# A graph kernel's opening joined into one block, and its first edge layer written out with label masks made by ScalarE

## The chip, the cores and the metric

The kernel runs on one NeuronCore of a Trainium2 chip. TensorE (PE) multiplies, VectorE (DVE), ScalarE (ACT) and GpSimd (POOL) do elementwise work, SyncE (SP) issues most DMAs, and POOL issues the indirect ones (gathers). The engines run their own programs in order and wait for one another on semaphores. The metric is the device time of one execution in microseconds (us); each kernel is run several times, and the median counts.

## The reference

Four blocks follow one another, each with a layer norm and a residual: a graph attention layer (8 heads of 32), a small mixture of experts, a second graph attention layer (4 heads of 64), a second mixture. There are 3125 nodes with 256 features and 50,000 edges, sorted by destination. The change concerns the norm and the first attention layer:

```python
h = (x @ W.T).reshape(N, H, F)                       # x is the normalised input
alpha = einsum('ehf,hf->eh', h[src], a_src) + einsum('ehf,hf->eh', h[dst], a_dst)
alpha = where(alpha >= 0, alpha, 0.2 * alpha)
exp_a = exp(alpha - segment_max(alpha, dst)[dst])
seg_sum = segment_sum(exp_a, dst)
agg = segment_sum(h[src] * (exp_a / max(seg_sum[dst], 1e-10))[:, :, None], dst) + bias
```

## The kernel before

Nodes lie in 25 windows of 128 (`WIN`), handled in rounds of five (`UNR`, `WROUNDS`). Edges lie in tiles of 128. A step is one tile seen from one window, so that all its edges are treated as if they ended in that window; there are 416 steps (`STEPS`), in 26 batches of 16 (`BATCH`, `BATCHES`).

`steps_of_edges` is a block of its own. SP loads the three edge lists and x, and stores them as rows in DRAM (`edge_rows`). DVE works out, from each tile's first and last window, which tile and window each step has (the `hit` matrices, summed by PE in 32 small matmuls, give `tile_i` and `win_i`). POOL gathers the tile of each step from `edge_rows`. From these rows DVE makes the label of every edge in its window (`rel`), the places where the destination changes (`cut`) and each step's first and last destination. SP writes the last as twelve single columns (`step_ends`, `step_win`), waits, and reads them back as rows; then it stores the labels (`step_rel`, `step_typ`) and the cuts, once per head (`step_cut8`, `step_cut4`). The block ends when all stores have landed.

`project_first` is the next block. It loads W and the two attention vectors, lets PE turn W and multiply it by the vectors, and goes through the windows in rounds: DVE takes the statistics of five windows (`Norm.on_vector`), ACT their square root, DVE normalises; per window PE turns the result (`ps_t`), ACT copies it (`xt`), PE multiplies (`ps_h`), ACT copies it out (`h`, `ad`), and SP stores the rows (`h_rows`), in two lots per round. At its end DVE splits the destination scores into three bf16 parts (`by_dst`).

`edges` with `L = FIRST` is the first edge layer. It runs in a hardware loop whose trip has three batches (a ring of three buffers, `R`), with a remainder behind it. In the trip of batch m, DVE also handles the scores of batch m + 1 and the masks of batch m + 2:

- POOL gathers one row of `h_rows` per edge, a step per instruction (line 848), and refills a buffer as its sums are done (`summed`).
- SP loads the labels of a batch broadcast to all 128 partitions, 512 KB (`load_rel`, line 810), and its cuts.
- DVE makes the mask `to_dst` (is this edge's destination node p?) with one comparison of 128x2048 (`masks`, line 873). PE multiplies it by `by_dst` (`look_first`, line 1134).
- DVE forms the scores (`scores_first`, lines 880 to 883), PE turns them, DVE scans for maxima (`step_maxima`), PE sorts these tips by head (`turn_tips`, line 1167), DVE carries the maximum across steps (`across_steps`, `fall` at line 936), ACT takes its exponential (`fall_factor`, line 1094), DVE puts that on a diagonal (`factors`, line 942), PE spreads it (`turn_context`), and DVE gets each edge's score less its maximum (`differences`), in between the adds of batch m. ACT takes the exponentials (`probabilities`, lines 1098 and 1100).
- Messages of a batch: DVE multiplies the rows of steps 0 to 7 by the probabilities (`values`, line 989), ACT those of steps 8 to 15 with 8 instructions per step (line 1089).
- DVE makes the one-hot matrices of the sums (`hot`, line 975), PE sums each step (line 1187) into one of six PSUM banks (`NB`), and DVE adds the bank to one of two accumulators (line 1005). A sum waits until its bank's earlier contents have been added.

The order on each engine is written out by hand in `period`. The second edge layer, `edges_second`, is written out without a loop already, and isn't changed.

Of the kernel before, what the change touches and what calls it, by code (L numbers as in the profile page):

```python
# [18 lines left out]
I32 = mybir.dt.int32  # L19
# [36 lines left out]
X_LOADS = 2  # L56
# [112 lines left out]
def steps_of_edges(nc, k, a):  # L169

    with ExitStack() as ctx:
        def sb(name, shape, dt=F32):
            return ctx.enter_context(nc.sbuf_tensor(name, shape, dt))

        def sem(name):
            return ctx.enter_context(nc.semaphore(name))

        tiles = sb("tiles", [TP, TC, 3, P], I32)
        ends_i = sb("ends_i", [TP, 2, TC], I32)
        ends_w = sb("ends_w", [TP, 2, TC])  # L180
        count = sb("count", [TP, TC])
        last_of = sb("last_of", [TP, TC])
        tril = sb("tril", [TP, TP])
        base = sb("base", [TP, TC])
        tot = sb("tot", [TP, TC])
        tile_g = sb("tile_g", [TP, TC, 2])
        iota_s = sb("iota_s", [TP, STEPS])
        hit = sb("hit", [TP, TC, STEPS])
        hit2 = sb("hit2", [TP, STEPS])
        step_no = sb("step_no", [SP, SC])  # L190
        tile_i = sb("tile_i", [SP, SC], I32)
        win_f = sb("win_f", [SP, SC])
        win_i = sb("win_i", [SP, SC], I32)
        win_x = sb("win_x", [SP, SC])
        rows = sb("rows", [SP, SC, 3, P], I32)
        rows_f = sb("rows_f", [SP, SC, 3, P])
        rel = sb("rel", [SP, SC, P])
        rel_b = sb("rel_b", [SP, SC, P], BF16)
        typ_b = sb("typ_b", [SP, SC, P], BF16)
        cut = sb("cut", [SP, SC, P + 4])  # L200
        ends_f = sb("ends_f", [SP, 2, SC])
        ends_r = sb("ends_r", [8, 2, STEPS])
        single = sb("single", [8, STEPS])
        ps_a = ctx.enter_context(nc.psum_tensor("ps_a", [P, 512], F32))
        ps_b = ctx.enter_context(nc.psum_tensor("ps_b", [P, 512], F32))
        ps_c = ctx.enter_context(nc.psum_tensor("ps_c", [P, 512], F32))

        ready = sem("pool_consts")
        pads = sem("tile_pads")
        loaded, all_loaded = k.loads_in, k.expect_loads(9)  # L210
        kept = sem("edges_kept")
        pe_done = sem("prep_pe")
        tile_ready = sem("tile_ready")
        gathered = sem("rows_gathered")
        stored = sem("prep_stored")
        reread = sem("ends_reread")
        block = ctx.enter_context(nc.Block())
        marks = {}

        FULL = E // P  # L220
        CL = TC - 1
        assert (FULL == CL * TP + TP - 2) and TP - 2 == 96

        @block.gpsimd
        def _(pool):

            pool.memset(tiles[96:TP, CL, 0, :], 4000).then_inc(pads, 1)
            pool.memset(tiles[96:TP, CL, 1:3, :], 0).then_inc(pads, 1)
            pool.wait_ge(pads, 2)
            pool.memset(tiles[96:97, CL, 0, :], NPAD - 1).then_inc(pads, 1)  # L230
            pool.wait_ge(pads, 3)

            pool.memset(k.x[:, WIN - 1, :], 0.0).then_inc(pads, 1)
            pool.wait_ge(pads, 4)
            c = Chain(pool, ready)
            pool.memset(k.win_row[:, STEPS:STEPS + BATCH], 0)
            pool.memset(k.ident[:, :], 0.0).then_inc(ready, 1)
            pool.memset(tril[:, :], 0.0).then_inc(ready, 1)
            pool.memset(k.ones[:, :], 1.0).then_inc(ready, 1)
            pool.memset(k.hsel8[:, :], 0.0).then_inc(ready, 1)  # L240
            pool.memset(k.hselT8[:, :], 0.0).then_inc(ready, 1)
            pool.memset(k.mask8[:, :], 1.0).then_inc(ready, 1)
            pool.memset(k.hsel4[:, :], 0.0).then_inc(ready, 1)
            pool.memset(k.hselT4[:, :], 0.0).then_inc(ready, 1)
            pool.memset(k.mask4[:, :], 1.0).then_inc(ready, 1)
            pool.memset(k.eps[:, :], EPS).then_inc(ready, 1)
            c.count = 10
            c.wait()
            pool.affine_select(out=k.ident[:, :], in_=k.ident[:, :], compare_op=ALU.not_equal, fill=1.0,
                               base=0, pattern=[[-1, P]], channel_multiplier=1).then_inc(ready, 1)  # L250

            pool.affine_select(out=tril[:, :], in_=tril[:, :], compare_op=ALU.is_ge, fill=1.0,
                               base=0, pattern=[[-1, TP]], channel_multiplier=1).then_inc(ready, 1)
            pool.iota(k.iota_row[:, :], pattern=[[1, P]], base=0, channel_multiplier=0,
                      allow_small_or_imprecise_dtypes=True).then_inc(ready, 1)
            pool.iota(k.iota_col[:, :], pattern=[[1, 1]], base=0, channel_multiplier=1,
                      allow_small_or_imprecise_dtypes=True).then_inc(ready, 1)
            pool.iota(iota_s[:, :], pattern=[[1, STEPS]], base=0, channel_multiplier=0,
                      allow_small_or_imprecise_dtypes=True).then_inc(ready, 1)
            pool.iota(step_no[:, :], pattern=[[SP, SC]], base=0, channel_multiplier=1,  # L260
                      allow_small_or_imprecise_dtypes=True).then_inc(ready, 1)
            pool.iota(tile_g[:, :, 0], pattern=[[TP, TC]], base=0, channel_multiplier=1,
                      allow_small_or_imprecise_dtypes=True).then_inc(ready, 1)
            c.count = 17
            for hsel, hselT, mask, H in ((k.hsel8, k.hselT8, k.mask8, H0), (k.hsel4, k.hselT4, k.mask4, H1)):
                c.wait()

                v = hselT[:, :].rearrange("h (s g) -> h s g", g=H)
                c.link(pool.affine_select(out=v, in_=v, compare_op=ALU.not_equal, fill=1.0, base=0,
                                          pattern=[[0, BATCH], [-1, H]], channel_multiplier=1))  # L270

                c.link(pool.affine_select(out=mask[:, :], in_=mask[:, :], compare_op=ALU.is_ge, fill=0.0,
                                          base=0, pattern=[[-H, BATCH]], channel_multiplier=1))
                c.link(pool.affine_select(out=mask[:, :], in_=mask[:, :], compare_op=ALU.is_ge, fill=0.0,
                                          base=H - 1, pattern=[[H, BATCH]], channel_multiplier=-1))
            marks["consts"] = c.count

            pool.wait_ge(kept, 16)
            pool.wait_ge(tile_ready, 1)
            for c4 in range(SC):  # L280
                pool.indirect_dma_start(out=rows[:, c4, :, :].rearrange("p a e -> p (a e)"), out_offset=None,
                                        in_=k.edge_rows[:, :],
                                        in_offset=bass.IndirectOffsetOnAxis(ap=tile_i[:, c4:c4 + 1], axis=0)
                                        ).then_inc(gathered, 16)

        @block.vector
        def _(v):
            c = k.chain_on(v)
            v.wait_ge(loaded, all_loaded)
            v.wait_ge(ready, marks["consts"])  # L290

            c.inc(v.tensor_single_scalar(ends_i[:, 0, :], tiles[:, :, 0, 0], 7, ALU.arith_shift_right))
            c.link(v.tensor_single_scalar(ends_i[:, 1, :], tiles[:, :, 0, P - 1], 7, ALU.arith_shift_right))
            c.link(v.tensor_copy(ends_w[:, :, :], ends_i[:, :, :]))
            c.link(v.scalar_tensor_tensor(out=count[:, :], in0=ends_w[:, 1, :], scalar=1.0,
                                          in1=ends_w[:, 0, :], op0=ALU.add, op1=ALU.subtract))
            marks["count"] = c.count

            v.wait_ge(pe_done, 1)
            c.link(v.tensor_copy(tot[:, :], ps_a[0:TP, 8:8 + TC]))  # L300
            c.link(v.tensor_copy(base[:, :], ps_a[0:TP, 0:TC]))
            for j in range(1, TC):
                c.link(v.tensor_tensor(base[:, j:TC], base[:, j:TC],
                                       tot[:, j - 1:j].to_broadcast([TP, TC - j]), ALU.add))
# [79 lines left out]
        def _(sp):  # L384
# [38 lines left out]
            sp.wait_ge(stored, 24 * 16)  # L423
            sp.wait_ge(reread, 32)


LOTS = ((0, 3), (3, UNR))


# [2566 lines left out]
```

## Time and profile before

| | us |
|---|---|
| median of 3 runs | 2138.39 |
| lowest and highest | 2134.63, 2140.31 |
| the profiled execution | 2136.79 |
| its span, first to last instruction | 2135.0 |
| opening, projection, first edge layer (stages of the span) | 64.8, 62.3, 596.3 |
| all that follows | 1411.6 |

| engine | busy us | share of the span |
|---|---|---|
| PE matmuls | 1434.3 | 67% |
| DVE | 1537.8 | 72% |
| ACT | 1159.2 | 54% |
| POOL | 1123.0 | 53% |

The shares are means over stages with different limits, so they don't tell what bounds a stage. In a timeline row, the first number is the start, the second the duration (of all instructions merged in the row), "xN" their count, and what stands in brackets is how long the engine had been idle before it and what ended that. PE's weight loads have rows of their own (PEld), and a DMA's issue is a row of the issuing queue (SPq).

### The profile page before, as it was taken

To read this page: it belongs to the slowest core of one execution; us is meant where nothing else is said; L and a number is where in the kernel's file an instruction comes from. 1 tells how busy PE (TensorE), PEld (TensorE's weight loads), DVE (VectorE), ACT (ScalarE), POOL (GpSimd) and SP (SyncE) were. 2 spreads that over 40 slices of the span, in tenths; PEclk is the share of its full clock that TensorE was granted. 3 is DMA by queue.
4 is the path that set the end of the run, shared out by engine and by line. 5 is a ranking of instruction groups with operands and counts; after the bars stand their busy time and mean duration, and the time that the engine had idled before them with its cause. 6 is when DMAs were issued, how large, how long until landed. Compare 5 with 4: busy or idle time off the path is not lost. (4 is left out here: it accounts for less than half of the span.)

```text
span 2135.0 us, 32345 instructions
## 1 busy us (share of the span) xinstructions
PE 1434.3 (67%) x7060; PEld 990.5 (46%) x7061; DVE 1537.8 (72%) x3957; ACT 1159.2 (54%) x4480; POOL 1123.0 (53%) x1162
## 2 busy tenths in 40 slices
PE   1535676767676427997866777777777778666076
PEld 1324444544444315775544555555555555354065
DVE  3346877887788881535867999989999999576233
ACT  0325666666667412322443777787777788632033
POOL 1047777777775300000437787777777785100455
PEclk9966777877777658998986988888888988775599
DMA  3344444444443008100467666666666664315464
GB/s 114 79 120 132 129 128 138 123 136 124 135 122 97 3 0 294 53 1 5 145 208 222 185 187 184 185 177 175 183 184 183 184 187 131 106 58 116 155 177 135
DMA packets 135501, 288.30 MB, mean 135 GB/s; under 512 B 24755, under 2 KB 66225, under 8 KB 135205
## 3 DMA queue, kind: packets, MB, share of 16 engines
q0 software_dynamic: 58192, 175.85, 29.1%
q1 hardware_dynamic: 77142, 110.63, 17.7%
q8 instruction: 55, 0.90, 0.2%
q14 instruction: 112, 0.92, 0.1%
HBM read 241.67 MB, written 48.86 MB: 136 GB/s over the span
## 5 line engine op out<-in xcount | busy, mean ns | idle before, releaser
L848 POOL DMA_INDIRECT e_rows<-h_rows,src_col x416 | 421.2, 1012 | 128.5 <-issue 116.5
L1395 POOL DMA_INDIRECT e_rows<-kv_rows,src_col x308 | 315.7, 1025 | 92.6 <-issue 49.3
L1187 PE MATMUL e_sum<-e_rows,e_of_dst 128*128 128x264 f32 x832 | 302.7, 516 | 88.2 <-DVE e_rows L989 81.6
L1089 ACT ACTIVATE e_rows<-e_rows 128x32 f32<-128x32 f32 x1664 | 357.7, 305 | 1.6 <-ACT e_rows L1100 0.2
L1611 ACT ACTIVATE e_rows<-e_rows 128x64 f32<-128x64 f32 x1232 | 313.2, 336 | 0.6
L1187 PEld LDWEIGHTS e_sum<-e_rows,e_of_dst 128*128 128x128 f32 x832 | 197.9, 255 | 145.2 <-issue 90.1
L1687 PE MATMUL e_query<-q,e_to_dst 128*128 x1248 | 214.3, 310 | 73.2 <-DVE e_prod L1447 72.5
L1725 PE MATMUL e_sum<-e_rows,e_of_dst 128*128 128x260 f32 x616 | 209.5, 470 | 14.4 <-DVE acc L1517 6.8
L1687 PEld LDWEIGHTS e_query<-q,e_to_dst 128*128 128x128 bf16 x1248 | 123.2, 104 | 128.8 <-issue 90.1
L1408 POOL TENSOR_TENSOR acc<-acc,e_taken 128x260 f32 x172 | 127.6, 742 | 48.2 <-DVE acc L1517 26.8
L1725 PEld LDWEIGHTS e_sum<-e_rows,e_of_dst 128*128 128x128 f32 x616 | 125.0, 227 | 40.3 <-ACT e_rows L1611 12.2
L1517 DVE TENSOR_TENSOR acc<-acc,e_sum 128x260 f32 x244 | 101.8, 417 | 57.1 <-PE e_sum L1725 29.1
L1453 DVE TENSOR_REDUCE e_scores<-e_prod 128x8 f32<-128x512 f32 x208 | 139.8, 672 | 0.0
L1395 POOL DMA_INDIRECT x<-kv_rows,src_col x108 | 110.1, 1019 | 31.8 <-issue 17.0
L1005 DVE TENSOR_TENSOR acc<-acc,e_sum 128x264 f32 x208 | 86.7, 417 | 44.1 <-PE e_sum L1187 41.3
L2222 POOL TENSOR_TENSOR xb<-acc,bo 128x1280 f32<-128x1280 f32 x3 | 7.4, 2470 | 197.3 <-DMA beta<-in_L_gnn_beta 197.3
L1611 ACT ACTIVATE x<-x 128x64 f32<-128x64 f32 x432 | 110.8, 336 | 0.2
L1441 DVE TENSOR_TENSOR e_rows<-e_rows,e_relation 128x512 f32<-128x512 f32 x154 | 104.4, 678 | 6.1 <-DMA e_rows<-kv_rows,src_col 5.4
L1680 PEld LDWEIGHTS e_relation<-rel,e_to_typ 64*128 64x128 bf16 x1248 | 54.4, 101 | 111.5 <-issue 88.8
L1680 PE MATMUL e_relation<-rel,e_to_typ 64*128 64x64 bf16 x1248 | 79.3, 202 | 36.0 <-issue 14.2
L1447 DVE TENSOR_TENSOR e_prod<-e_rows,e_query 128x512 f32<-128x512 f32 x154 | 103.4, 672 | 0.0
L2052 PE MATMUL ps_h<-xt,w 128*128 128x320 f32 x320 | 91.1, 445 | 3.9 <-ACT hid L2070 3.1
(403 smaller groups left out, 2926.1 us busy)
## 6 DMA issues: line engine op xcount, KB each, us to landing
sorted_rows<-zeros SPq DMA_DIRECT2D x1, 14560.0 KB
rows<-sorted_rows SPq DMA_DIRECT2D x56, 260.0 KB, 3.0
e_rel<-step_rel SPq DMA_DIRECT2D x27, 512.0 KB, 4.1
e_to_dst<-step_rel SPq DMA_DIRECT2D x26, 512.0 KB, 5.8
e_rows<-h_rows,src_col POOLq DMA_INDIRECT x416
e_to_typ<-step_typ SPq DMA_DIRECT2D x26, 256.0 KB, 8.3
e_rows<-kv_rows,src_col POOLq DMA_INDIRECT x308
kv_rows<-kv SPq DMA_DIRECT2D x5, 768.0 KB, 3.5
```

What stands on the lines that cost most here:

```text
L848: pool.indirect_dma_start(out=g[b][:, s, :], out_offset=None, in_=rows_of[:, :], in_offset=bass.IndirectOffsetOnAxis(ap=k.src_col[:, at + ...
L1089: ins = act.activation(x, x, ACT.Copy, scale=g[b][:, s, plo + h:plo + h + 1])
L1187: pe.matmul(psm[s % NB], of_dst[q % HOTS][:, s % GROUP, :], g[b][:, s, mlo:mhi], start=True, stop=True).then_inc(summed, 1)
L1395: pool.indirect_dma_start(out=rows_at(t, 1)[:, 0, :], out_offset=None, in_=k.kv_rows[:, :], in_offset=bass.IndirectOffsetOnAxis(ap=k.src_c ...
L1408: pool.tensor_tensor(acc[:, w[t % 8], :], acc[:, w[t % 8], :], taken[j % NS][:, :], ALU.add).then_inc(added, 1)
L1441: c.inc(v.tensor_tensor(keys, keys, ps_r[q % 2].unsqueeze(2).to_broadcast([P, QP, H, F]), ALU.add))
L1447: v.tensor_tensor(prod[q % 2][:, :, :], rows_at(m * BATCH + q * QP, QP)[:, :, 0:D], ps_q[q % 2][:, :, :], ALU.mult).then_inc(look_used, 1)
L1453: v.tensor_reduce(sc2[:, at, :], prod[q % 2][:, :, :].rearrange("p s (h f) -> p s h f", h=H), AX_X, ALU.add).then_inc(scored, 1)
L1611: ins = act.activation(x, x, ACT.Copy, scale=row[:, plo + h:plo + h + 1])
L1680: mm = pe.matmul(ps_r[q % 2][:, t, :], to_typ[b][:, s * P:(s + 1) * P], k.by_typ[:, j, :], start=(j == 0), stop=(j == 2))
L1687: mm = pe.matmul(ps_q[q % 2][:, t, :], to_dst[b][:, s * P:(s + 1) * P], k.by_dst[:, w[t], j, :], start=(j == 0), stop=(j == 2))
L1725: pe.matmul(psm[t % NB], of_dst[q][:, s % GROUP, :], rows_at(t, 1)[:, 0, plo:R1], start=True, stop=True).then_inc(summed, 1)
```

## The change

`steps_of_edges` and `project_first` become one block, `prepare_and_project`. SP loads W and the attention vectors (five DMAs) ahead of x, and x in five pieces, one per round. DVE's work is one written-out list that alternates steps of both (below). `xn` and `h` get two rounds of buffers; the rows of a round are stored among the cuts.

`edges` becomes `edges_first`, written out for the first layer alone, without a loop. The labels of a batch are loaded into one partition (4 KB). PE spreads each quarter of them to 128 partitions by a matmul with a row of ones (`spread_piece`, into a PSUM bank of its own, so `NB` is five). ACT takes the absolute difference of label and partition number per quarter (`apart_piece`), and then relu of one less that for the whole batch (`masks`): 1 where they are equal, 0 elsewhere. Each batch's first label comes from one load of all of them (`first_rel`). The mask on DVE and two small copies there go; the running maximum lies in one row for all steps (`run`). ACT reports each step's messages instead of each group's.

```diff
+        @block.vector          # prepare_and_project
+            ends_of_tiles()
+            tiles_of_steps()
+            attention_columns()
+            normalise(0)
+            windows_of_steps()
+            normalise(1)
+            rows_of_steps()
+            normalise(2)
+            columns_of_steps()
+            normalise(3)
+            normalise(4)
+            joins_of_steps()
+            split_destinations(0, 4 * UNR)
+            split_destinations(4 * UNR, WIN)
...
+        @block.scalar
+            act.wait_ge(wt, 1)
+            act.copy(wx[:, :, 0:D], ps_w[:, :, :]).then_inc(wxr, 1)
+            act.wait_ge(wt, 2)
+            act.copy(wx[:, :, D:RW], ps_v).then_inc(wxr, 1)
+            act.wait_ge(ready, CONSTS)
+            norm.on_scalar(act, 0, k.eps)
+            for w in range(WIN + 1):
+                if w < WIN:
+                    turn(w)
+                if w:
+                    take(w - 1)
+                if w % UNR == UNR - 2 and w // UNR + 1 < WROUNDS:
+                    norm.on_scalar(act, w // UNR + 1, k.eps)
...
+            store_rows(0)          # SP, after the twelve columns are issued
+            store_rows(1)
             sp.wait_ge(stored, 12 * 16)
...
+            store_cuts(H0, k.step_cut8)
+            store_rows(2)
+            store_cuts(H1, k.step_cut4)
+            store_rows(3)
+            store_rows(4)
             sp.wait_ge(stored, 24 * 16)
```

```diff
-            sp.dma_start(rel[b][:, :], k.step_rel[bass.ds(m * BATCH, BATCH), :].rearrange("s e -> (s e)")
-                         .partition_broadcast(P)).then_inc(rel_in[b], 16)
+            sp.dma_start(rel[m % 2][:, :], k.step_rel[m * BATCH:(m + 1) * BATCH, :].rearrange("(o s) e -> o (s e)", o=1)
+                         ).then_inc(rel_in[m % 2], 16)
...
-    NB = 6 if first else 3
+    NB = 5
+    ps_rel = ps("spread", [P, PIECE])
...
-            v.tensor_scalar(to_dst[b][:, :], rel[b][:, :], k.iota_col[:, 0:1], None, ALU.is_equal
-                            ).then_inc(masks_ready, 1)
...
+        def apart_piece(m, piece):          # ScalarE
+            act.wait_ge(spread, m * PIECES + piece + 1)
+            act.activation(apart[:, at], ps_rel[:, :], ACT.Abs, scale=-1.0, bias=k.iota_col[:, 0:1]
+                           ).then_inc(mask_parts, 1)
+        def masks(m):
+            act.wait_ge(mask_parts, m * (PIECES + 1) + PIECES)
+            act.activation(to_dst[m % R][:, :], apart[:, :], ACT.Relu, scale=-1.0, bias=k.ones[:, 0:1]
+                           ).then_inc(mask_parts, 1)
...
+        for m in range(LAST_BATCH):         # ScalarE
+            act.wait_ge(prob_in_rows, m + 1)
+            for piece in range(PIECES):
+                apart_piece(m + 2, piece)
+                values(m, [8 + piece])
+            masks(m + 2)
+            fall_factor(m + 1)
+            values(m, range(12, 16))
+            probabilities(m + 1)
...
+        def spread_piece(m, piece):         # TensorE
+            if m or piece:
+                pe.wait_ge(mask_parts, m * (PIECES + 1) + piece)
+            pe.matmul(ps_rel[:, :], ones_b[:, :], rel[m % 2][:, piece * PIECE:(piece + 1) * PIECE],
+                      start=True, stop=True).then_inc(spread, 1)
...
+        for m in range(LAST_BATCH):         # TensorE
+            spread_piece(m + 2, 0)
+            turn_scores(m + 1)
+            spread_piece(m + 2, 1)
+            sums(m, range(0, 2))
+            turn_tips(m + 1)
+            spread_piece(m + 2, 2)
+            sums(m, range(2, 5))
+            spread_piece(m + 2, 3)
+            sums(m, range(5, 8))
+            turn_context(m + 1)
+            sums(m, range(8, 10))
+            look_up(m + 2)
+            sums(m, range(10, 14))
+            turn_probabilities(m + 1)
+            sums(m, range(14, BATCH))
...
+        for m in range(LAST_BATCH):         # VectorE
+            scores(m + 1)
+            hot(m, 0)
+            w = load_windows(m)
+            rescale(m, w)
+            values(m, 0, 0)
+            values(m, 0, 1)
+            step_maxima(m + 1)
+            hot(m, 1)
+            values(m, 1, 0)
+            values(m, 1, 1)
+            across_steps(m + 1)
+            add(m, [0], w)
+            hot(m, 2)
+            add(m, [1], w)
+            factors(m + 1)
+            add(m, [2], w)
+            hot(m, 3)
+            add(m, [3], w)
+            add(m, range(4, 8), w)
+            differences(m + 1, w, [8, 9, 10])
+            add(m, range(11, BATCH), w)
```

## Rows read from the trace of the kernel before

**Rows 1.** Busy time by stage: stretch, its length, PE, PEld, DVE, ACT, POOL, PEclk, DMA, GB/s.

```profile
0.00:64.80 64.80, 8.40 (x46) 7.93 (x47) 17.00 (x49) 0.00 (x0) 9.22 (x36) 1.00 0.47 122
64.80:127.10 62.30, 43.41 (x162) 31.15 (x162) 22.37 (x99) 27.59 (x84) 0.53 (x3) 0.88 0.18 59
127.10:723.40 596.30, 383.50 (x1472) 264.05 (x1472) 465.99 (x1381) 376.84 (x1743) 421.52 (x421) 0.74 0.43 122
```

**Rows 2.** Timeline of the opening: tile numbers, gathered rows, the twelve columns, their return.

```profile
20.77 0.16 DVE L321 CAST tile_i<-ps_b 104x4 int32<-104x4 f32 x1 [5.87 <-PE ps_b L371]
...
29.26 0.96 DVE L330 CAST rows_f<-rows 104x1536 f32<-104x1536 int32 x1 [7.39 <-DMA rows<-edge_rows,tile_i]
...
30.52 3.24 SPq L405 DMA_DIRECT2D step_ends<-ends_f  x8
...
45.36 0.26 SPq L411 DMA_DIRECT2D ends_r<-step_ends  x1
```

**Rows 3.** Busy time while the cuts are stored.

```profile
47.70:62.70 15.00, 0.00 (x0) 0.00 (x0) 4.20 (x6) 0.00 (x0) 0.00 (x0) 1.00 0.86 179
```

**Rows 4.** Timeline of the projection.

```profile
69.82 1.65 PE L617 MATMUL ps_a<-ablk,w 128*128 128x16 f32 x7
...
71.72 1.28 ACT L468 ACT_TABLE_LOAD   x1
...
73.57 1.71 DVE L471 TENSOR_SCALAR xn<-x,ln_mv,ln_rstd 128x256 f32<-128x256 f32 x5
...
83.63 1.70 DVE L471 TENSOR_SCALAR xn<-x,ln_mv,ln_rstd 128x256 f32 x5
```

**Rows 5.** All instructions of line 880, a batch's first on DVE: duration, first and last start.

```profile
L880 DVE TENSOR_REDUCE e_scores<-e_look x26: 550/551/559, 150.4 to 688.0; 128x128 f32<-128x384 f32 x26
```

**Rows 6.** All instructions of line 848, the gathers.

```profile
L848 POOL DMA_INDIRECT e_rows<-h_rows,src_col x416: 945/949/1447, 128.2 to 676.3; - x139
```

**Rows 7.** Timeline: batch 1's scores; then one whole batch and the next one's scores.

```profile
170.64 0.56 DVE L880 TENSOR_REDUCE e_scores<-e_look 128x128 f32<-128x384 f32 x1 [11.41 <-DMA e_rows<-h_rows,src_col]
...
408.25 0.55 DVE L880 TENSOR_REDUCE e_scores<-e_look 128x128 f32<-128x384 f32 x1
...
413.12 2.12 PE L1187 MATMUL e_sum<-e_rows,e_of_dst 128*128 128x264 f32 x4 [3.29 <-DVE e_rows L989]
...
415.17 0.28 PE L1167 MATMUL e_turned<-e_tip,hsel 128*8 128x32 f32 x2
...
417.08 0.20 ACT L1094 ACTIVATE e_factor<-e_fall 8x1 f32<-8x1 f32 x1 [3.08 <-DVE e_fall L936]
...
417.19 6.87 ACT L1089 ACTIVATE e_rows<-e_rows 128x32 f32<-128x32 f32 x32
...
418.45 0.21 DVE L942 SCALAR_TENSOR_TENSOR e_diag<-ident,e_factor 8x8 f32<-8x8 f32 x1
...
423.63 3.52 PE L1187 MATMUL e_sum<-e_rows,e_of_dst 128*128 128x264 f32 x8
...
432.43 0.56 DVE L880 TENSOR_REDUCE e_scores<-e_look 128x128 f32<-128x384 f32 x1 [3.61 <-issue]
```

**Rows 8.** Busy time in the stretch of that batch's first two sums.

```profile
413.10:415.40 2.30, 2.28 (x7) 1.30 (x7) 2.27 (x8) 0.90 (x5) 1.69 (x3) 0.50 0.36 88
```

**Rows 9.** Groups by line and shape: count, busy us, mean ns of one, idle before.

```profile
L873 DVE TENSOR_SCALAR e_to_dst<-e_rel,iota_col 128x2048 bf16<-128x2048 bf16 x27 | 19.9, 735 | 5.6 <-DMA e_rel<-step_rel 5.6
...
L1618 ACT ACTIVATE e_of_dst<-iota_row,rel_col 128x128 f32<-128x128 f32 x208 | 65.7, 387 | 0.9 <-PEq L2151 0.9
...
L1621 ACT ACTIVATE e_of_dst<-e_of_dst,ones 128x512 f32<-128x512 f32 x52 | 37.5, 722 | 1.7
...
L579 ACT COPY wx<-ps_w 128x512 f32<-128x512 f32 x1 | 0.6, 586 | 3.9 <-PE ps_w L612 3.9
...
L1680 PE MATMUL e_relation<-rel,e_to_typ 64*128 64x64 bf16 x1248 | 79.3, 202 | 36.0 <-issue 14.2 <-DVE e_to_dst L1432 14.0 <-DVE e_rows L1441 5.9
```

**Rows 10.** Timeline of POOL: a gather beside the mask on DVE.

```profile
398.84 1.41 POOL L848 DMA_INDIRECT e_rows<-h_rows,src_col  x1 [0.30 <-issue]
```

More of the change, by code:

```diff
@@ new lines, in _ @@
+            assert c.count == SELECTED
+            pool.wait_ge(kept, 16)
+            pool.wait_ge(k.dve_steps, marks["tile"])
+            for c4 in range(SC):
+                pool.indirect_dma_start(out=rows[:, c4, :, :].rearrange("p a e -> p (a e)"), out_offset=None,
+                                        in_=k.edge_rows[:, :],
+                                        in_offset=bass.IndirectOffsetOnAxis(ap=tile_i[:, c4:c4 + 1], axis=0)
+                                        ).then_inc(gathered, 16)
@@ L669, with edges_first @@
 PAIRS = BATCH // QP
[L672 to L686 removed]
+def edges_first(nc, k, ctx, accs):
+    H, F, PH = H0, F0, BATCH * H0
+    n = "e0_"
     def sb(name, shape, dt=F32):
@@ L726, in edges @@
     fac = sb("fac", [P, H])
-    NB = 6 if first else 3
-    ZEROED = 2 if first else 5
-    psm = [ps(f"sum{b}", [P, BANK])[:, 0:MW] for b in range(NB)]
+    NB = 5
+    psm = [ps(f"sum{b}", [P, BANK])[:, 0:R0] for b in range(NB)]
     ps_t = ps("turned", [P, BANK])
@@ L935, in across_steps @@
+            c.link(v.tensor_tensor(ctxt[:, 1, :], back[:, 1:BATCH + 1], k.joined[0:H, 0, lo + 1:lo + BATCH + 1],
+                                   ALU.add))
             c.link(v.tensor_tensor(new_max[:, :], back[:, 0:1], ctxt[:, 0, 0:1], ALU.max))
@@ L1067, in _ @@
-        differences(0, 0)
-        masks(*after(0, 0, 1))
-        periods(v, period, 0, BATCHES - 2, c, 15 + 2 * len(accs) + (2 if first else PAIRS))
-        m, i, b = BATCHES - 1, (BATCHES - 1) // R, (BATCHES - 1) % R
-        w = load_windows(m)
-        rescale(m, w)
-        for q in range(GROUPS):
-            make(i, b, q)
-            if q or not first:
-                lo = (q - first) * GROUP
-                add(m, range(lo, lo + GROUP), w)
-        if first:
-            add(m, range(BATCH - GROUP, BATCH), w)
+        scores(0)
@@ L1151, in look_pairs @@
[L1151 to L1156 removed]
         def turn_scores(m):
[L1159 to L1161 removed]
+            pe.wait_ge(scored, m + 1)
+            wait(pe, prob_in_rows, m)
             pe.transpose(ps_t[:, 0:P], sc2[:, :, :].rearrange("p s h -> p (s h)"), k.ident[:, :]
@@ L1220, in _ @@
-        if first:
-            look_first(0, 0, False)
-        else:
-            w = load_windows(0)
-            pe.wait_ge(masks_ready, 1)
-            for q in range(PAIRS):
-                look_second(0, 0, q, w)
+                    pe.wait_ge(hot_ready, m * GROUPS + q + 1)
+                if q in BY_ACT:
+                    pe.wait_ge(msg_ready, m * len(BY_ACT) * GROUP + (s - BY_ACT[0] * GROUP + 1))
+                wait(pe, added, t - NB + 1)
+                pe.matmul(psm[t % NB], of_dst[q][:, s % GROUP, :], g[m % R][:, s, :], start=True, stop=True
+                          ).then_inc(summed, 1)
@@ L1227, in _ @@
+        pe.wait_ge(filled, FILLED)
+        for m in two:
+            for piece in range(PIECES):
+                spread_piece(m, piece)
+        look_up(0)
         turn_scores(0)
```

1126 lines of the change are left out of this document (457 added, 669 removed).

## The prediction

> **What bounds the kernel now.** I read the stages first: the opening (edge steps) takes 64.8 us, the first projection 62.3 us and the first edge layer 596.3 us [rows 1]; everything after 723.4 us isn't touched. In the opening I then read the timeline for what each engine waits on. DVE finds the tile of every step at 20.77 us, sits idle until the gathered rows are cast at 29.26, and SP spends 30.52 to 45.36 writing twelve tiny columns and waiting for them before it may read them back and start the mask rows ("cuts") [rows 2]. Those are moved at 179 GB/s with the DMA engines 0.86 busy [rows 3], and the stage ends with them: after 30.5 us no compute engine sets its end. In the projection the reverse holds: PE, ACT and DVE hand windows to each other with 10 us per round of five [rows 4], and the DMA share is 0.18 [rows 1]. Two stages with different limits run one after the other.
>
> In the edge layer the last view is one batch. Its 416 gathers start at 128.2 and 676.3, first and last, so POOL issues one every 1.32 us, 21.1 us per batch of 16. DVE's first operation of a batch goes from 170.6 in batch 1 to 688.0 in batch 25, 24 batches at 21.56 us [rows 5 to 7]. So POOL and the DVE chain are nearly equal, and DVE is the later one: at the loop's back edge it stands idle for 3.61 us every third batch [rows 7]. ACT isn't the limit: it waited 3.08 us for the running maximum before its small exponential [rows 7].
>
> **The change: the opening.** Opening and projection share one block. What moves: five weight loads ahead of x on SP's queue, x in five pieces, and on DVE `normalise(0)` ahead of the tile numbers. DVE's own work up to the hits is as before. PE still runs the 32 small matmuls for which DVE waited until 20.77 us [rows 2], before the weight columns (1.65 us [rows 4]) that ACT copies before its table load. From that load to the first normalised window it took 73.57 - 71.72 = 1.85 us [rows 4], so the first one comes near 24.5, and five take 1.71. Tile numbers thus leave DVE at about 26.4 in place of 20.77, 5.7 us later, and all that hangs on them moves by as much: cast 35.0, columns stored from 36.2, returned at 51.1. From 45.36 to the end of the block took 19.4 us, which gives 70.5. Behind the cuts SP has now queued three rounds of projected rows, 2.0 MB (three times five windows of 128 rows of 264 floats); at the 179 GB/s of [rows 3] that is 11 us if nothing hides it, 2 if all but the last store does. So the stores end between 72 and 82; I take 78, nearer to the full price because DMA is already 0.86 busy there. The compute chain is shorter: five rounds at 8 to 10 us from 24.5, the last about 10 us long, and then the split, end near 68 to 76. The edge layer starts at 78 instead of 127.1: **49 us saved**, bounds 42 and 56.
>
> **The change: the edge layer.** Removed per batch: DVE's mask (0.735 us [rows 9]), two copies of 8 partitions (I take 0.15 for both), the label broadcast, and the loop's back edges, 3.61 / 3 = 1.2 us per batch. Alone, that brings DVE below POOL's pace. Added: four matmuls that spread the labels, four ACT passes of 128x512 out of PSUM and one of 128x2048. One sums bank of six goes to the spread.
>
> Prices. The spread, 512 columns from one partition: above the 0.202 us of a 64-column bf16 matmul, below a whole fp32 sum (3.52 / 4 = 0.9 us [rows 7]); I take 0.4, nearer to its type. A first pass: 0.586, the copy of 128x512 out of PSUM, to 0.722, the same size with a bias; taken 0.6. The second: ACT's 128x128 took 0.387 and 128x512 0.722, 0.87 ns per element of a row, so 2048 give 0.722 + 1536 x 0.87 = 2.06; above, four times 0.722 = 2.9; below, DVE's 0.735 [rows 9]. I take 2.0 because slope and engine are its own. In all 4.4 us more on ACT per batch, where its eight steps of 6.87 / 4 = 1.72 already take 13.7 [rows 7].
>
> ACT does have that much idle time, so the sum alone would hide it. The order decides. ACT now does pass 0, step 8, pass 1, step 9, pass 2, step 10, pass 3, step 11, the second pass, and only then the small exponential that DVE's `factors` waits for; and pass 2 can't start until PE has issued spread 2, which stands behind `turn_tips`. With the scores of the batch at 0 (408.25 in [rows 7]): tips run from 6.92 to 7.2, behind two sums that took 2.12. Then spread 0.4, pass 0.6, step 1.72, pass 0.6, step 1.72, second pass 2.0, exponential 0.2: 14.4. DVE stood at `factors` at 10.20 and would now be there at 10.05, so **DVE stalls 4.3 us** with fourteen adds, a one-hot and `differences` queued behind it, and the next batch's scores behind those. From `factors` to the next scores it took 432.43 - 3.61 - 418.45 = 10.4; without the mask 9.7. But add 2 stands behind `factors`, and with five banks sum 7 needs add 2 and the context needs sum 7: one add and one sum (3.52 / 4 = 0.9 us) that PE used to have behind it come in front of its look-up and its six last sums, which end the batch: up to 1.3 more, 11.0 to 11.4 then. I take 10.6. The cycle is 14.4 + 10.6 = 25.0 us, against 21.56: **24 x 3.44 = 83 us lost**. Bounds: with the second pass at 0.735, passes of 0.5 and the two sums at the faster clock (0.9 us sooner), 11.8 + 9.7 = 21.5, no change; with every price at its upper end about 27.4, +140.
>
> The first batch waits for 16 gathers as before, and its ten ACT passes (about 9 us) lie beside them. Labels and cuts are loaded two and three batches ahead; the smaller label load frees nothing that was waited for, since only the first batch's look-up waited for it.
>
> The Trainium skill, page "ScalarE: Activation LUTs", section "Rules for kernel authors", tells to put relu and other cheap functions on VectorE and not on ScalarE. The same page, "What ACT_TABLE_LOAD costs", puts a 128x2048 activation with a bias pointer at about 1.99 us; by it, an estimate, the cycle would be 25.0 all the same. The trace agrees with that slope ([rows 9]: 0.87 ns per element), and no run here shows that length.
>
> **Sum.** The profiled execution took 2136.8 us with a span of 2135.0; the median of the three runs is 2138.4, 1.6 above it, and I carry the differences over to the median: 2138.4 - 49 + 83 = 2172.
>
> **Rivals.** A, ACT's work is hidden and POOL sets the pace, faster. Speaks for it: ACT idles enough in total, and DVE loses 2 us per batch. A gather takes 0.95 plus a gap of 0.30; one beside DVE's mask took 1.41 [rows 10]. Then 416 gathers at 1.25 are 520, plus what other DVE operations hold back (548 measured, less up to 0.46 per removed mask, say 7) = 541, and DVE's lag behind POOL (688.0 against 676.3 + 0.95, some 10 us) goes too: 17 us gained in the layer, 2138.4 - 49 - 17 = 2072. It decides where the exponential is out before DVE comes to it, at 10.05. Against it: two steps alone behind the tips (3.44 us) end past that at 7.2 + 0.4 + 3.44. By the Trainium skill, page "SBUF — State Buffer", section "SBUF: two separate sides", a DVE operation in a two-port mode locks GpSimd out while it writes DMA descriptors; the 1.41 agrees, and the rule pays only if gathers set the pace.
>
> B, the stall is there but short: PE keeps the higher of its two clock levels while the first sums run, and the knock-on through the banks doesn't come. Those sums ran at a granted clock of 0.50 [rows 8], which is 1.2 of 2.4 GHz; at 1.0 they would end about 0.9 sooner, and with a rest of 9.7 the cycle is 13.5 + 9.7 = 23.2, some less with cheaper passes: 24 x 1.3 to 1.7 = +31 to +41, 2120 to 2130. Against it: PE still waits for DVE ahead of those sums, as it did before their slow stretch.
>
> C, the joined opening saves little: SP's queue is in order, and a wait for rows of a late round stops the cuts behind it, or the tiny columns and the row stores slow each other. An end near 95 instead of 78 gives 2189, with the layer's loss.
>
> **How the numbers follow.** Forecast 0.68, A 0.13, B 0.11, C 0.08. About 0.3% (6 us) is what a measurement of this kernel can tell from no change. Faster: A and most of B, 0.22. The same: the rest of B and 0.07 of the forecast's low end (a cycle near 23.6), 0.09. Slower: 0.69. The range reaches from 2106, which takes in B and leaves A out, to 2205, a cycle near 26 or C; the upper bounds beyond, all at once, I leave out.
>
> **What would show it.** The profile after should have DVE idle before the `factors` line for about 4 us in each batch, released by ACT; ACT idle before its third pass, released by PE; POOL waiting for sums, which it hardly does now; scores 25 us apart. In the opening, the cast near 35 us and the edge layer's first gather near 79. I am wrong if scores come 21 us apart with DVE waiting for gathers (A), if the second pass is far from 2 us, or if the first gather comes after 90.

## The result, and the profile after

| | us | ratio to before, 95% interval |
|---|---|---|
| before, 10 runs beside it | 2133.2 | |
| after, 9 runs | 2176.9 (2170.4 to 2184.4) | 1.020 (1.018 to 1.022) |
| the profiled execution after, and its span | 2180.2, 2178.4 | |

The change makes the kernel 2.0% slower. By stage (columns as in [rows 1]): opening and projection together, the first edge layer, and all that follows.

```profile
0.00:78.90 78.90, 46.27 (x208) 36.83 (x208) 39.84 (x152) 22.89 (x84) 9.73 (x39) 0.93 0.63 147
78.90:769.30 690.40, 459.85 (x1560) 285.47 (x1560) 448.48 (x1302) 489.49 (x1873) 413.63 (x421) 0.67 0.32 85
769.30:2178.40 1409.10, 1004.55 (x5380) 691.49 (x5380) 1029.92 (x2428) 754.11 (x2653) 690.17 (x702) 0.81 0.50 145
```

Against [rows 1] the edge layer begins 48.2 us earlier (78.9 for 127.1) and lasts 94.1 us longer (690.4 for 596.3); what follows takes 2.5 us less. -48.2 + 94.1 - 2.5 = 43.4, which is the difference of the spans, 2178.4 - 2135.0. ACT's busy time in the layer rose from 376.8 to 489.5 us, and PE's granted clock fell from 0.74 to 0.67.

The opening's timeline (start, duration, engine, line; in brackets idle time and what ended it), for [rows 2] and [rows 4]:

```profile
25.76 0.15 DVE L358 CAST tile_i<-ps_b 104x4 int32<-104x4 f32 x1
...
34.17 0.96 DVE L369 CAST rows_f<-rows 104x1536 f32<-104x1536 int32 x1
...
35.44 6.68 SPq L621 DMA_DIRECT2D step_ends<-ends_f  x8
...
52.27 0.29 SPq L629 DMA_DIRECT2D ends_r<-step_ends  x1
...
53.61 0.38 ACT L502 COPY h<-ps_h 128x264 f32<-128x264 f32 x1 [9.45 <-DMA h_rows<-h]
...
57.28 0.19 DVE L206 RECIPROCAL ln_rstd<-ln_std 128x5 f32<-128x5 f32 x1 [10.87 <-ACT ln_std L210]
...
75.74 0.20 DVE L405 CAST ad<-ad0f 128x40 bf16<-128x40 f32 x1 [4.23 <-ACT ad0f L503]
...
78.91 0.25 SPq L754 DMA_DIRECT2D e_rel<-step_rel  x1
```

In the layer, the first operation of a batch on DVE and the gathers (count: shortest, median and longest in ns, first and last start), for [rows 5] and [rows 6]:

```profile
L794 DVE TENSOR_REDUCE e_scores<-e_look x26: 550/550/558, 101.4 to 736.4; 128x128 f32<-128x384 f32 x26
...
L782 POOL DMA_INDIRECT e_rows<-h_rows,src_col x416: 940/946/1723, 79.7 to 717.4; - x139
```

Batch 1's scores stand at 121.3, so a batch takes (736.4 - 121.3) / 24 = 25.63 us, 4.07 more than before. 24 of these are 97.7 us, the whole loss of the layer and a little more. The waits of the program (who waited for whom: us in total, times, the longest):

```profile
ACT e_apart L934 <- PE e_spread L993: 138.0, 82, 7.3
DVE e_diag L828 <- ACT e_factor L954: 130.9, 24, 5.6
POOL e_rows L782 <- PE e_sum L1035: 118.2, 64, 3.1
...
PE e_sum L1035 <- DVE acc L882: 90.1, 24, 4.0
```

DVE waits 5.45 us per batch for the exponential, ACT waits for spread quarters, POOL for sums (12 us in all before). One batch shows why; scores, PE's and ACT's rows behind them, the diagonal, then the probabilities and the next scores, for [rows 7]:

```profile
404.12 0.55 DVE L794 TENSOR_REDUCE e_scores<-e_look 128x128 f32<-128x384 f32 x1
...
410.44 0.28 PE L1015 MATMUL e_turned<-e_tip,hsel 128*8 128x32 f32 x2
410.65 0.60 PE L993 MATMUL e_spread<-e_rel,e_ones_b 1*128 1x512 bf16 x1
411.18 3.01 PE L1035 MATMUL e_sum<-e_rows,e_of_dst 128*128 128x264 f32 x6
414.12 0.60 PE L993 MATMUL e_spread<-e_rel,e_ones_b 1*128 1x512 bf16 x1
...
411.29 0.69 ACT L934 ACTIVATE e_apart<-e_spread,iota_col 128x512 bf16<-128x512 f32 x1 [2.60 <-PE e_spread L993]
411.87 1.79 ACT L949 ACTIVATE e_rows<-e_rows 128x32 f32<-128x32 f32 x8
414.76 0.69 ACT L934 ACTIVATE e_apart<-e_spread,iota_col 128x512 bf16<-128x512 f32 x1 [1.10 <-PE e_spread L993]
415.35 1.79 ACT L949 ACTIVATE e_rows<-e_rows 128x32 f32<-128x32 f32 x8
417.04 1.99 ACT L941 ACTIVATE e_to_dst<-e_apart,ones 128x2048 bf16<-128x2048 bf16 x1
418.93 0.19 ACT L954 ACTIVATE e_factor<-e_fall 8x1 f32<-8x1 f32 x1
419.03 6.87 ACT L949 ACTIVATE e_rows<-e_rows 128x32 f32<-128x32 f32 x32
427.05 0.31 ACT L958 ACTIVATE e_prob<-e_diff 128x128 f32<-128x128 f32 x1 [1.15 <-DVE e_diff L844]
...
419.15 0.21 DVE L828 SCALAR_TENSOR_TENSOR e_diag<-ident,e_factor 8x8 f32<-8x8 f32 x1 [5.26 <-ACT e_factor L954]
...
429.13 0.55 DVE L794 TENSOR_REDUCE e_scores<-e_look 128x128 f32<-128x384 f32 x1
```

The reader should look at the last bracket on ACT: 1.15 us. Between the diagonal and the probabilities, ACT's row has no more room than that, though DVE's stall ahead of the diagonal is 5.26 us long.

### The profile page after: what moved, and what is told of

It is laid out like the page before. It is cut to its first block and busy times, and to the rows that moved or that the text cites. A ratio compares the mean times of both kernels' runs of the same rounds, so it can differ in the third digit from the quotient of the medians.

```text
span 2178.4 us, 30976 instructions
## 1 busy us (share of the span) xinstructions
PE 1510.7 (69%) x7148; PEld 1013.8 (47%) x7148; DVE 1518.2 (70%) x3882; ACT 1266.5 (58%) x4610; POOL 1113.5 (51%) x1162
## 5 line engine op out<-in xcount | busy, mean ns | idle before, releaser
L782 POOL DMA_INDIRECT e_rows<-h_rows,src_col x416 | 413.3, 993 | 226.2 <-PE e_sum L1035 118.2
L1035 PE MATMUL e_sum<-e_rows,e_of_dst 128*128 128x264 f32 x832 | 359.7, 585 | 160.3 <-DVE acc L882 90.1
L949 ACT ACTIVATE e_rows<-e_rows 128x32 f32<-128x32 f32 x1664 | 364.5, 307 | 0.1
L1035 PEld LDWEIGHTS e_sum<-e_rows,e_of_dst 128*128 128x128 f32 x832 | 218.1, 285 | 240.5 <-DVE acc L882 100.0
L934 ACT ACTIVATE e_apart<-e_spread,iota_col 128x512 bf16<-128x512 f32 x104 | 71.1, 684 | 138.0 <-PE e_spread L993 138.0
L1552 PEld LDWEIGHTS e_sum<-e_rows,e_of_dst 128*128 128x128 f32 x616 | 126.3, 229 | 38.2 <-ACT e_rows L1438 12.1
```

Source lines behind the costliest of these rows:

```text
L782: pool.indirect_dma_start(out=g[t // BATCH % R][:, t % BATCH, :], out_offset=None, in_=k.h_rows[:, :], in_offset=bass.IndirectOffsetOnAxis ...
L949: ins = act.activation(x, x, ACT.Copy, scale=row[:, D + h:D + h + 1])
L1035: pe.matmul(psm[t % NB], of_dst[q][:, s % GROUP, :], g[m % R][:, s, :], start=True, stop=True).then_inc(summed, 1)
L1552: pe.matmul(psm[t % NB], of_dst[q][:, s % GROUP, :], rows_at(t, 1)[:, 0, plo:R1], start=True, stop=True).then_inc(summed, 1)
```

## Experiments

Theory 1: the exponential's place behind the second pass sets the pace. Theory 2: it is ACT's whole row, kept open by waits for spread quarters. Rivals: POOL sets the pace; the lost sixth bank does. Each kernel starts from the one after, unless said otherwise; ratios are to the kernel before on the same chip.

**The exponential moved**, in the first kernel ahead of the second pass, in the other further ahead, behind the first pass of the third quarter.

```diff
-            masks(m + 2)               # exp_before_relu
             fall_factor(m + 1)
+            masks(m + 2)
...
                 apart_piece(m + 2, piece)     # exp_before_pass3
+                if piece == 2:
+                    fall_factor(m + 1)
                 values(m, [8 + piece])
             masks(m + 2)
-            fall_factor(m + 1)
```

> The changed kernel, with one edit on ScalarE: the exponential of the maximum's fall stands ahead of the second pass over the labels (128x2048, 1.99 us), not behind it. In the changed kernel DVE waits 5.26 us for it at the diagonal in the batch at 406.9, and 24 such waits make 130.9 us. If that wait alone sets the pace (theory 1), the diagonal comes 2.0 us earlier in each of 24 batches: -48 us, near 2129. If ScalarE's own row is the next to be full (theory 2): its messages of steps 12 to 15 end at 425.90 whatever stands ahead of what, and it waited only 1.15 us behind them for the differences; so about 1.1 us a batch comes back, -26 us, near 2151. If the wait were covered by something else (POOL, banks): 2177, no change.

> The changed kernel, with the same exponential still earlier: behind the first pass over the third quarter, where in the changed kernel ScalarE gets at 411.98, 0.4 us before the fall is there. DVE's wait at the diagonal (5.26 us) should all but go. If that wait alone sets the pace, up to 5 us a batch come back, -120 us, until POOL or DVE is the bound near 21.5 us a batch: 2075 to 2085. If ScalarE's row is full behind it (18.9 us of work a batch, and 1.0, 2.6 and 1.1 us of waits for the spread quarters, none of which this edit touches), it is again the 1.15 us in front of the probabilities: -26 us, near 2151, as with the smaller move; then ScalarE's waits for spread quarters stay at about 138 us.

Measured: 2142.5 us, ratio 1.004 (1.003 to 1.006), and 2140.6, 1.003 (1.001 to 1.005). The pace is 24.1 and 23.9 us. DVE's wait at the diagonal fell to 85.3 us in the first and went in the second (diagonal 9.7 us after the scores, as before the change), and yet both gave about 35 us, not 48 and 120. Theory 1 falls: taking away the whole stall of 5.45 us a batch was worth 1.7. Theory 2 had 26 us, and so was nearer, but 8 to 10 us short. ACT's timeline of one batch in the second kernel, then PE's look-up and the add on DVE that the differences need:

```profile
408.85 0.69 ACT L934 ACTIVATE e_apart<-e_spread,iota_col 128x512 bf16<-128x512 f32 x1 [1.01 <-PE e_spread L994]
...
416.37 0.69 ACT L934 ACTIVATE e_apart<-e_spread,iota_col 128x512 bf16<-128x512 f32 x1 [2.69 <-PE e_spread L994]
417.22 0.20 ACT L954 ACTIVATE e_factor<-e_fall 8x1 f32<-8x1 f32 x1 [0.16 <-DVE e_fall L822]
...
419.75 0.69 ACT L934 ACTIVATE e_apart<-e_spread,iota_col 128x512 bf16<-128x512 f32 x1 [0.64 <-PE e_spread L994]
...
422.03 1.99 ACT L941 ACTIVATE e_to_dst<-e_apart,ones 128x2048 bf16<-128x2048 bf16 x1
423.92 6.24 ACT L949 ACTIVATE e_rows<-e_rows 128x32 f32<-128x32 f32 x29
...
424.16 2.23 PE L1004 MATMUL e_look<-ad,e_to_dst 128*128 x16 [1.29 <-ACT e_to_dst L941]
...
427.75 0.43 DVE L882 TENSOR_TENSOR acc<-acc,e_sum 128x264 f32 x1 [3.48 <-issue]
```

From 416.37 on ACT waits 0.16 + 0.64 = 0.80 us: its row is full, except for the three waits for spread quarters. The second pass ends at 424.0, PE's look-up waits for it, and sums 10 and later stand behind the look-up, so the add of step 10 comes late and DVE idles 3.48 us.

**The waits taken away.** TensorE's order alone, and then with the exponential ahead of the second pass:

```diff
             spread_piece(m + 2, 1)
+            spread_piece(m + 2, 2)
             sums(m, range(0, 2))
             turn_tips(m + 1)
-            spread_piece(m + 2, 2)
-            sums(m, range(2, 5))
             spread_piece(m + 2, 3)
-            sums(m, range(5, 8))
+            sums(m, range(2, 8))
```

> The changed kernel with only TensorE's order edited: the third quarter of the labels is spread ahead of sums 0 and 1 (not behind the tips), the fourth right behind the tips (not behind sums 2 to 4). ScalarE's order stays, with the exponential behind the second pass. In the changed kernel ScalarE waits 2.60 and 1.10 us a batch (411.29, 414.76) for these two quarters while it could work. If its order of waits is the cause (theory 2), its row closes up by about 3.5 us, the diagonal comes 3.5 us earlier with no touch on the exponential, and the pace falls from 25.63 to about 22.1 us: 24 x -3.5 = -84, near 2093 (2085 to 2105). If what holds ScalarE is its work (18.9 us a batch and the exchange of the probabilities), or the spread pieces delay sums and tips by as much as they give, less than 1 us a batch comes back: above 2150.

> Both moves: TensorE's two spread quarters earlier, and ScalarE's exponential ahead of the second pass. Theory 2 gives no wait at the diagonal to speak of, and ScalarE's work of 18.9 us is under POOL's pace, so the gathers set it: 21.5 us a batch as with the mask on DVE, 2177 - 24 x 4.1 = 2079 (2070 to 2090), level with the kernel that has the mask on DVE (2075.5), not better. If the mask on DVE is what slows the gathers there (it holds DVE 0.74 us a batch), this one is faster than 2070.

Measured: 2086.2, ratio 0.981 (0.978 to 0.984), pace 22.0; and 2066.3, 0.972 (0.967 to 0.976), pace 20.9. The first was forecast at 2093 and 22.1: ACT's wait for spreads fell from 138.0 to 65.8 us, and DVE's at the diagonal to 50.2, without touching the exponential. Theory 2 holds: the same passes, at the same price, cost 4% more or less by where TensorE issues two of the four quarters. In the second kernel gathers set the pace, and it came out lower than forecast (2079 us): 20.9 us a batch and not the 21.5 of the mask on DVE.

```profile
L782 POOL DMA_INDIRECT e_rows<-h_rows,src_col x416: 945/949/1716, 77.4 to 616.3; - x139
its engine sat idle before it (us, times) until:
  issue: 122.4, 401
  PE e_sum L1035: 4.6, 15
```

(All gathers of the kernel with both moves, and POOL's idle time by what ended it: sums hold it up for 4.6 us, 118.2 in the kernel after.)

**Each part alone.** The mask back on DVE from broadcast labels, six banks, with the joined opening and the layer without a loop; and the joined opening with the looped edge layer of before.

```diff
+            v.tensor_scalar(to_dst[m % R][:, :], rel[m % R][:, :], k.iota_col[:, 0:1], None, ALU.is_equal
+                            ).then_inc(masks_ready, 1)     # mask_on_dve: DVE, behind the add of step 3
...
-                edges_first(nc, k, inner, [k.acc0, k.acc0_odd])
+                edges(nc, k, FIRST, inner, [k.acc0, k.acc0_odd])     # opening_alone
```

> The changed kernel with the mask made as before: labels loaded broadcast to 128 partitions (512 KB a batch), one comparison on DVE behind the add of step 3, no spread, no passes on ScalarE, six banks for the sums. The joined opening and the edge layer without a loop stay. If the mask's place is what costs, the pace goes back to 21.6 us or a little under (two small copies fewer on DVE, no loop): 24 x -4.1 = -98 us, and the kernel is near 2075 (2060 to 2090), faster than both. If writing the layer out costs something by itself (register loads, code), it stays above 2090.

> The joined opening of the changed kernel, with the looped edge layer of the kernel before, unchanged. The first gather should come near 79.7 and not at 128.2: -48.5 us, 2085 (2080 to 2090), and the pace of the edge layer stays at 21.56 us a batch. If part of the opening's gain is given back in the layer (its first labels and cuts loaded beside late stores), the first scores come later than 23 us behind the first gather and the time is above 2090.

Measured: 2075.5, ratio 0.973 (0.970 to 0.977), and 2084.8, 0.976 (0.973 to 0.980). So the opening alone saves 2133.85 - 2084.83 = 49.0 us, and nothing of it is given back. The paces are 21.5 and 21.7 against 21.56 before: writing the layer out took away the loop's stall of 3.61 us every third batch [rows 7] and gained next to nothing per batch, because gathers follow each other without a wait. Of the change's parts, the mask's move to ACT, with the orders of TensorE and ACT that came with it, makes the whole loss.

**The bank.** Sum 7 put behind the context; and the mask on DVE with five banks.

```diff
-            sums(m, range(5, 8))       # context_before_sum7
+            sums(m, range(5, 7))
             turn_context(m + 1)
-            sums(m, range(8, 10))
+            sums(m, range(7, 10))
...
-    NB = 6                             # mask_on_dve_nb5
+    NB = 5
```

> The changed kernel with sum 7 put behind the context on TensorE, and nothing else. In the changed kernel the context stands behind sum 7, and that waits with five banks for the add of step 2, which stands behind the diagonal: context at 421.00, diagonal done at 419.36. The prediction priced this knock-on at 0.9 us a batch: -22 us, near 2155, and no change of the diagonal's place (15.2 us after the scores). If ScalarE's row sets the pace and leaves 1.15 us ahead of the probabilities, the same 0.9 to 1.1. If the bank was only waiting beside something longer: 2177, no change.

> The kernel with the mask on DVE (2075.5), with five banks for the sums in place of six. The bank was given up for the spread in the changed kernel. If gathers set the pace there (POOL waited 6.4 us in all for sums), the bank costs nothing: 2075, within 5 us. If the bank by itself costs the prediction's 0.9 us a batch: 2097. With the mask on DVE the diagonal is not late, so the add of step 2 is not either, and the first is the likelier.

Measured: 2183.2, ratio 1.026 (1.023 to 1.029), no faster than the kernel after (1.020), rather slower; and 2075.9, 0.976 (0.973 to 0.979), level with six banks. In the first, the context came right behind the diagonal (419.28), and the differences still came at 426.85: their last add waits for sum 10, which stands behind the look-up. PE's row of that kernel:

```profile
419.55 0.63 PE L1020 MATMUL e_turned<-e_ctxt,hselT 8*128 8x32 f32 x2 [2.98 <-DVE e_diag L828]
...
420.50 3.01 PE L1035 MATMUL e_sum<-e_rows,e_of_dst 128*128 128x264 f32 x6
423.30 1.54 PE L1003 MATMUL e_look<-ad,e_to_dst 128*128 x16
```

So the context's wait for the bank is worth nothing, and with the mask on DVE five banks cost nothing. But this edit leaves sum 7, which waits for the bank, between the diagonal and the look-up (it is the first of the three sums from 420.50, two matmuls each), and PE has no gap from the context to sum 10. What a sixth bank would give the kernel after, by taking that sum (3.01 / 3 = 1.0 us) out of this row, no run shows.

**Who slows the gathers.** The two fastest kernels side by side, and two additions to the one with both moves: an unused comparison on DVE, and an unused broadcast load of the labels.

```diff
+            for j in range(2):         # both_moves_compare: DVE, behind the add of step 3
+                c.link(v.tensor_scalar(again[:, :], again[:, :], k.iota_col[:, 0:1], None, ALU.is_equal))
...
+            for j in range(2):         # both_moves_load: SP, per batch, steps = one half of the batch's
...
+                sp.dma_start(again[:, :], k.step_rel[steps, :].rearrange("s e -> (s e)").partition_broadcast(P)
+                             ).then_inc(again_in, 16)
```

> The kernel with both moves (spread quarters earlier, exponential ahead of the second pass) once more, to stand beside the mask on DVE on one chip. In its first look the gathers had no gap over 1 us after the first three batches, each took 0.995 us and 0.305 of issue, so 16 take 20.8 us; with the mask on DVE each took 1.037 and 0.305, 21.5 a batch. If that difference is real, this kernel is 24 x 0.65 = 16 us faster than the other in this set (2060 against 2075); if the first was chance, both are level within 5 us.

> The kernel with the mask on DVE and broadcast labels once more, on the same chip as the kernel with both moves. Its gathers beside the 128x2048 comparison took 1.57 us and those beside no DVE instruction 0.95. 2075 by the first theory (16 us behind the other), level with the other by the second.

> The kernel with both moves, with a comparison added on DVE that nobody uses: a 128x1024 bf16 tile against the partition number, twice per batch, behind the add of step 3, where the mask stood. It is as much DVE work as the mask (0.73 us a batch) without its labels' load. If a DVE instruction of this kind holds the gathers up while it runs, the gathers beside it take over 1.3 us, the mean goes from 0.995 to about 1.035, and the kernel loses 24 x 0.65 = 16 us (2075). If it was the labels' load that slowed the gathers: no change (2060).

> The kernel with both moves, with the broadcast load of the labels added that nobody uses: 512 KB a batch to 128 partitions, in two halves, one after the other. If the load's traffic slows the gathers, the mean gather goes from 0.995 towards 1.035 and the kernel loses 16 us (2075). If DVE's comparison does it: no change (2060, within 5 us).

Measured: 2061.9, ratio 0.968 (0.966 to 0.970); 2080.2, 0.975 (0.973 to 0.977); 2067.4, 0.970 (0.967 to 0.972); 2057.3, 0.965 (0.963 to 0.967). The intervals of the first two, 18 us apart, don't overlap, and the kernel with both moves beats before and after: 3.2% under the one, and by 0.968 / 1.020 some 5% under the other. The gathers' group (count, busy us, mean ns, idle before) of the kernel with both moves:

```profile
L782 POOL DMA_INDIRECT e_rows<-h_rows,src_col x416 | 408.9, 983 | 126.9 <-issue 123.5
```

The same group with the mask on DVE:

```profile
L775 POOL DMA_INDIRECT e_rows<-h_rows,src_col x416 | 432.0, 1039 | 127.0 <-issue 120.3
```

432.0 - 408.9 = 23.1 us of longer gathers cover the difference. In the trace with the mask on DVE that has the 432.0, 27 gathers run at the same time as a mask and take 1.58 us in the mean; all 416 with both moves take 0.98. So 27 x 0.60 = 16 of the 23 us lie in these 27. A timeline of the first kernel with the mask on DVE shows one of the longest of them:

```profile
175.34 1.71 POOL L775 DMA_INDIRECT e_rows<-h_rows,src_col  x1 [0.30 <-issue]
175.49 0.73 DVE L787 TENSOR_SCALAR e_to_dst<-e_rel,iota_col 128x2048 bf16<-128x2048 bf16 x1
177.35 0.95 POOL L775 DMA_INDIRECT e_rows<-h_rows,src_col  x1 [0.31 <-issue]
```

And two timelines of the kernel with the unused comparison in two halves (both merged in one row), with the one-hot matrix (`hot`) ahead of the first:

```profile
174.75 0.68 DVE L862 TENSOR_TENSOR e_of_dst<-iota_row,rel_col 128x512 f32<-128x512 f32 x1
175.14 1.15 POOL L784 DMA_INDIRECT e_rows<-h_rows,src_col  x1 [0.30 <-issue]
175.69 1.00 DVE L916 TENSOR_SCALAR e_again<-e_again,iota_col 128x1024 bf16<-128x1024 bf16 x2
...
342.89 0.95 POOL L784 DMA_INDIRECT e_rows<-h_rows,src_col  x1 [0.30 <-PE e_sum L1039]
343.04 1.04 DVE L916 TENSOR_SCALAR e_again<-e_again,iota_col 128x1024 bf16<-128x1024 bf16 x2
```

The kernel with both moves has no comparison on DVE, but the one-hot matrices lengthen gathers there too:

```profile
415.35 0.68 DVE L860 TENSOR_TENSOR e_of_dst<-iota_row,rel_col 128x512 f32<-128x512 f32 x1
415.51 1.34 POOL L782 DMA_INDIRECT e_rows<-h_rows,src_col  x1 [0.30 <-issue]
```

The labels' load is cleared: with it the kernel is no slower. DVE's mask holds the gather above for about as long as it runs itself (1.71 - 0.95 = 0.76 us against 0.73). The comparison in two halves doesn't: at 342.89 it begins 0.15 us into the gather, just as the mask does, and the gather takes 0.95. The 1.15 of the other gather is the one-hot's doing, which ended 0.29 us into it: with both moves, a gather into which a one-hot ran for 0.12 us or more (there are 48) ended 0.81 to 0.83 us behind that one-hot. So the added comparison was no stand-in for the mask, its forecast of 16 us was wrong, and the kernel's interval overlaps that without it. That the mask holds up the gathers beside it is shown, and that these make 16 of the 23 us (some of them lie beside a one-hot too). Why the comparison of 128x1024 in place doesn't hold them stays open.

## Why the prediction was right, and where it missed

- **Opening, 49 us saved: held in size, with one step wrong.** Tile numbers at 25.8 (26.4 forecast), cast at 34.2 (35.0), columns from 35.4 (36.2), their return at 52.3 (51.1), layer at 78.9 (78); the opening alone gives 49.0. The step on the compute chain missed its mechanism. I let the rounds run through at 8 to 10 us; ACT had to wait 9.45 us until the rows of round 0 had been stored before it could reuse their buffer, DVE waited 10.87 for ACT's square root, and the chain ended at 76.9, just past its bound of 76. The forecast's 78 stood for row stores piled up behind the cuts. By the trace the last row store waited for the compute chain instead: it was issued at 75.66, 0.1 us behind ACT's last copy of rows (75.19 + 0.38), the DMA engines were busy until 77.5, and the layer's first load is at 78.91. So the time of this step came out right partly by luck.
- **Prices: near.** Spread 0.50 us in the mean (0.4 forecast), first pass 0.684 (0.6), second pass 1.990 (2.0). These are the means of the groups of lines 993, 934 and 941.
- **The order, exponential at 14.2 and diagonal at 14.4 after the scores: right in mechanism, but for one wait, and 0.6 to 0.8 short.** In the batch above the spread comes at 410.65 - 404.12 = 6.5 (7.2 forecast) and the diagonal at 15.0; over all batches it is 15.2. The missing term is pass 3: it waits 1.10 us for spread 3, which TensorE issues behind sums 2 to 4 (3.01 us). I had chained spread 2 and forgotten that spread 3 stands in a queue as well. So the stall is 5.45 us, not 4.3.
- **The rest of 10.6 us: right in size by luck, wrong in cause.** 25.63 - 15.2 = 10.4. I built it from a fixed stretch of DVE's row and 0.9 us for the bank. The stretch isn't fixed: with the diagonal back at 9.7, it became 23.9 - 9.7 = 14.2. Behind the diagonal the batch waits for whichever row ends last, and ACT's, which the prediction took to have room, was full up to 1.15 us. The bank's 0.9 is shown neither way: its part through the context is worth nothing, and its part through the look-up wasn't tried.
- **The cycle: 25.0 forecast, 25.63 measured**, 83 us forecast, 94 in the stage.
- **Rival A** named its condition as the exponential being out before DVE comes to it. That isn't enough (2140.6); ACT's waits for spreads have to go too. With both gone, POOL sets the pace as the rival said, at 20.7 to 20.9 us a batch (541 us for 416 gathers, its estimate, is 20.8), and its 2072 stands beside 2062 to 2066. Its price for the mask, 0.46 us from [rows 10], holds more than the mask: a one-hot matrix (398.46 to 399.13) ran into the start of that gather as well.
- **Rival B** falls: in the batch above the first sums ran at a granted clock of 0.60 (408.70 to 410.52), against 0.50 [rows 8] and not 1.0, and over the layer a matmul of the sums took 585 ns in the mean, against 516 before. **Rival C** falls with the first gather at 79.7.
- The Trainium skill, page "ScalarE: Activation LUTs", section "Rules for kernel authors", would have left the mask on VectorE. By the pair as it stands the runs agree (2075 against 2177); with both moves, the kernel with ScalarE's mask of 4.7 us a batch is faster than the one with VectorE's of 0.73 (2062 against 2080), because gathers set the pace of both and the mask on VectorE lengthens them.

## What to carry to other kernels

When work is moved to an engine that has idle time, lay its whole row out with the waits in it: idle time that lies in front of a wait for another engine's queue can't take work, and each piece of a moved step must be looked up in the queue that issues it. A stall that the profile names is worth only the distance to the next row that is nearly full; here 5.45 us of stall were worth 1.7. Move the producers of a waiting engine first (two matmuls earlier took the ratio from 1.020 to 0.981), and the consumer's order second.

## What the runs showed of the hardware

- A gather of about 0.95 us took 1.71 where a 128x2048 bf16 comparison of 0.73 us began on DVE 0.15 us into it, and 0.95 where two of 128x1024 in place began there. With both moves, a gather into which a one-hot of 128x512 f32 on DVE ran for 0.12 us or more ended 0.82 us behind the one-hot's end. The Trainium skill, page "SBUF — State Buffer", section "SBUF: two separate sides", has a port pair that DVE and GpSimd share locked for the whole instruction by whichever of them starts first, for DVE operations in a two-port mode or with two inputs in SBUF. The gathers behind a one-hot agree with that; the gather of 1.71 us had itself begun ahead of the mask, and the in-place comparison shows no such lock.
- A broadcast load of 512 KB per batch beside the gathers cost nothing (2057.3 against 2061.9).
- Between 100 and 610 us, in the middle of the edge layer, PE's granted clock was 0.67 in the kernel after, whose sums kept PE waiting for 160.3 us in the layer, and 0.74 with both moves, where it was 30.5 us; both are means over the two levels, 0.50 (1.2 GHz) and 1.0 (2.4 GHz). A matmul of the sums took 585 and 507 ns in the mean.
